# A fused attention and routed feed-forward layer on one core: key tiles cleared on another engine, values of two key tiles in one group, the router's logits in parts, and the last batch's rows in a buffer of their own

## The chip, the cores and the metric

The kernel runs on one core of a Trainium2 chip. The metric is the device time of one execution in microseconds (us). Five engines work side by side, each with its own instruction stream, and meet at semaphores: TensorE (PE; its weight loads stand apart as PEld), VectorE (DVE), ScalarE (ACT), GpSimd (POOL) and SyncE (SP), which here only issues DMAs. TensorE's clock has two levels, 1.2 and 2.4 GHz; the profile gives the granted one as a share, 0.50 or 1.00.

## The reference

x is 8 batches of 1024 tokens with 256 features, in float32. One layer is computed: causal attention with 16 heads of 16 features over the normalised x, then a feed-forward part in which each token goes to 2 of 8 experts.

```python
x = x + attn(layernorm(x))
# attn: qkv = x @ qkv_w + qkv_b; causal softmax(q k^T / 4) v; @ out_w + out_b
x = x + ffn(layernorm(x))
# ffn: r = x / rms(x) / 16 * router_scale; logits = r @ router_w   (8 experts)
#      probs = softmax(logits); the top 2, their weights renormalised, * per_expert_scale
#      sum over the 2 experts of weight * (gelu(x @ g0[e].T) * (x @ g1[e].T)) @ linear[e]
```

## The kernel before

There are two blocks. The first does attention and routing for all batches and scatters each token's normalised row, with its number and weight, into lists by expert in DRAM (`routed`). The second walks over 136 tiles of 128 rows of these lists and adds the experts' results to the output.

*A slot.* The first block is a software pipeline of 64 slots: 8 batches (`b`) times 8 pairs of heads (`s`). Scores are computed twice. In the first pass (`max_scores`, L1183, with the causal mask added by L1186) VectorE takes the maxima of each query's row (`reduce_piece`, L785). In the second (`shifted_scores`, L1196) the keys stand on the rows, the maxima come in as four extra rows of the operands, and ScalarE takes the exponentials (`exps`, L626). GpSimd clears the causal triangle on the diagonal (`mask`, L531), and TensorE multiplies with V (`values`, L1234) into a PSUM bank `OB`. V has 32 columns per head and half, so that four small matmuls stand side by side in the array. A slot has 12 steps (`u`). Step u does a few max pieces of the next slot, exp piece u of this one, and what the table `VALUES_AT` names: the values of one of the 8 key tiles (`kt`; those for 6 and 7 in steps 0 and 1 of the next slot). At u = 3 the finished output is turned (L1242) and normalised on VectorE.

*The ring.* All scores and projections go through three PSUM buffers in fixed rotation (`RING`, `slot_uses`, `count_uses`). A use waits until the one three places before has been read by VectorE or ScalarE. The engines run in program order; no planner is there, the order is written out in tables. The exponentials go to three buffers (`probs[kt % 3]`), and `exps` waits on `s_pv`, the count of value groups done, before it overwrites one.

*Beside the slots* (`beside`) stand, spread over the steps, the next batch's normalisation, its turning (`xturn`, L1093), the query and key units (`qk`, L1125, 4 per batch, each split into a high and a low part by ScalarE at L608 and VectorE at L763 and stored to DRAM by `store_split`), its values (`v`, L1136), and the batch before's output projection (`add`, L1145), second normalisation, turning (`hturn`) and routing. The router's logits (`router_logits`, L1153) are one block of 32 matmuls at slot 6, step 9, for all 8 token tiles; `rank` follows in slot 7. Loops over b = 1 to 6 have one body.

*The start.* VectorE fills the eight key tiles `KT` with zeros and ones (L684 to L687), 20 fills, each waited for before the next. Then it normalises x of batch 0. The start's units run in two halves: turn two pairs of token tiles, two qk units, two v units, then the same for the second half. The staging buffers for a unit are two, one for queries and one for keys, so unit n waits for the stores of unit n - 2. SyncE then loads the rows of the first slots back, and the first scores follow.

*The end.* After the last slot the last batch's output is projected and normalised. `normalise_rows` (L846) writes to `rows[0]`, which the scatters of the batch before (L512, 16 on GpSimd) still read, so VectorE first waits for `s_listed`. Turning, logits, choice, ranks and `place` (from L929) follow, then 16 more scatters, and the second block begins when these have landed.

## Time and profile before

| | us |
|---|---|
| time, median of 3 runs | 2757.57 (2751.3 to 2765.36) |
| the profiled execution | 2756.67 |
| its span, first to last instruction | 2754.9 |
| TensorE busy | 2469.7 (90%) |
| VectorE busy | 1283.5 (47%) |
| ScalarE busy | 946.0 (34%) |
| GpSimd busy | 633.9 (23%) |

Busy time is the union of an engine's instruction times; waiting for a semaphore isn't counted. "Idle before" names what ended an engine's wait. A matmul's end is modelled, so a distance between two starts says more than a duration. The whole span has a mean granted clock of 0.928.

### The profile page before, as it was taken

What the parts mean: (1) busy time and instruction counts of PE and PEld (TensorE: products, weight loads), DVE (VectorE), ACT (ScalarE), POOL (GpSimd) and SP (SyncE); (2) the same over time, 40 slices, a digit from 0 to 9 for tenths busy, and PEclk for the clock granted to TensorE, in tenths of its full rate; (3) what the DMA queues carried; (4) which work ended last, traced back from release to release, by engine and by line L of the source; (5) the groups of instructions that cost most, each with busy time, mean ns of one, the idle gap of its engine ahead of it and who ended that gap; (6) DMA issues with size and microseconds to landing.
All of it is one profiled execution on the core that took longest, in us unless ns stands there. A gap on an engine that the chain in (4) does not pass through costs nothing. (4 is left out here: it accounts for less than half of the span.)

```text
span 2754.9 us, 46385 instructions
## 1 busy us (share of the span) xinstructions
PE 2469.7 (90%) x13728; PEld 1466.1 (53%) x13729; DVE 1283.5 (47%) x2618; ACT 946.0 (34%) x1474; POOL 633.9 (23%) x959
## 2 busy tenths in 40 slices
PE   4788998988998999898998999894699999999998
PEld 2444555555555555555555555553366666666665
DVE  5645656655565565555566456555122212122211
ACT  1243444343443443334344344441122222222222
POOL 0011211231132123113113212314322222222222
PEclk9799999799899889979989998996799999999999
DMA  3322223132133212313312223214222222222222
GB/s 123 85 71 80 52 72 110 42 104 93 41 89 108 65 50 92 114 41 97 101 40 86 89 78 104 59 59 170 56 45 45 44 45 44 45 45 44 44 45 32
DMA packets 122780, 196.18 MB, mean 71 GB/s; under 512 B 14400, under 2 KB 80576, under 8 KB 121824
## 3 DMA queue, kind: packets, MB, share of 16 engines
q1 hardware_dynamic: 94512, 158.92, 19.6%
q0 software_dynamic: 25776, 33.84, 7.3%
q8 instruction: 101, 1.65, 0.3%
q10 hardware_dynamic: 2304, 1.05, 0.1%
q14 instruction: 87, 0.71, 0.1%
HBM read 99.11 MB, written 94.64 MB: 70 GB/s over the span
## 5 line engine op out<-in xcount | busy, mean ns | idle before, releaser
L626 ACT ACTIVATE shared<-ring 128x1024 f32<-128x1024 f32 (+3 forms) x768 | 612.7, 810 | 911.6 <-PE ring L1196 724.1
L785 DVE TENSOR_REDUCE maxima<-ring 128x2 f32<-128x1024 f32 (+3 forms) x768 | 706.6, 952 | 401.4 <-PE ring L1183 281.8
L1183 PE MATMUL ring<-KT,QT 96*128 96x512 f32 (+3 forms) x1536 | 501.9, 424 | 105.7 <-DVE maxima L785 69.6
L531 POOL TENSOR_SCALAR_AFFINE_SELECT shared<-shared 128x256 f32<-128x256 f32 x512 | 208.3, 410 | 1404.6 <-ACT shared L626 1348.5
L1196 PE MATMUL ring<-QT,KT 100*128 100x512 f32 (+3 forms) x1536 | 497.5, 412 | 23.3 <-DVE maxima L785 8.3
L1482 PE MATMUL ring<-shared,xT 128*128 x1088 | 514.8, 596 | 1.2 <-DVE work L1439 0.7
L1234 PE MATMUL OB<-shared,V 128*32 128x256 f32 (+2 forms) x4864 | 418.6, 410 | 15.7 <-POOL shared L531 11.0
L1183 PEld LDWEIGHTS ring<-KT,QT 96*128 96x128 f32 x1536 | 267.9, 206 | 259.4 <-DVE maxima L785 141.9
L1383 POOL DMA_INDIRECT out<-rows x136 | 211.3, 1554 | 597.0 <-DVE rows L1446 575.9
L1196 PEld LDWEIGHTS ring<-QT,KT 100*128 100x128 f32 x1536 | 265.0, 208 | 121.8 <-issue 30.4
L1439 DVE TENSOR_TENSOR work<-work,ring 128x512 f32<-128x512 f32 x136 | 93.5, 687 | 475.0 <-PE ring L1482 475.0
L1482 PEld LDWEIGHTS ring<-shared,xT 128*128 128x128 f32 x1088 | 197.0, 191 | 141.2 <-issue 134.3
L1499 PE MATMUL ring<-shared,work 128*128 x1088 | 257.5, 380 | 0.8 <-ACT work L1412 0.8
L1234 PEld LDWEIGHTS OB<-shared,V 128*32 128x32 f32 x4864 | 138.3, 113 | 213.8 <-issue 127.5
L1412 ACT ACTIVATE work<-OB 128x512 f32<-128x512 f32 x136 | 81.2, 597 | 474.8 <-PE OB L1490 474.8
L1499 PEld LDWEIGHTS ring<-shared,work 128*128 128x128 f32 x1088 | 196.2, 190 | 22.8 <-issue 1.7
L1186 PE MATMUL ring<-later_key,identb 128*128 128x128 bf16 x1024 | 154.7, 235 | 0.0
L1446 DVE TENSOR_SCALAR rows<-ring,rows 128x256 f32<-128x256 f32 x136 | 65.8, 484 | 185.2 <-PE ring L1499 183.8
L512 POOL DMA_INDIRECT routed<-rows,slot_index x128 | 126.6, 989 | 46.7 <-issue 25.6
L1125 PE MATMUL ring<-shared 128*128 128x512 f32 x256 | 122.8, 625 | 2.5 <-ACT shared L598 1.4
L763 DVE SCALAR_TENSOR_TENSOR shared<-ring,qk_bias,shared 128x512 fp32r<-128x512 f32 x64 | 45.1, 746 | 149.7 <-ACT shared L608 149.7
L1402 ACT ACTIVATE xT<-OB 128x256 f32<-128x256 f32 x136 | 52.1, 383 | 157.5 <-PE OB L1472 157.5
(148 smaller groups left out, 1611.8 us busy)
## 6 DMA issues: line engine op xcount, KB each, us to landing
split_qk<-shared SPq DMA_DIRECT2D x96, 512.0 KB, 3.7
QT<-split_qk SPq DMA_DIRECT2D x64, 384.0 KB, 4.0
KT<-split_qk SPq DMA_DIRECT2D x128, 192.0 KB, 4.4
rows<-routed SPq DMA_DIRECT2D x136, 129.0 KB, 2.1
xin<-x SPq DMA_DIRECT2D x16, 512.0 KB, 4.5
shared<-x SPq DMA_DIRECT2D x8, 1024.0 KB, 6.6
out<-shared SPq DMA_DIRECT2D x8, 1024.0 KB, 6.3
shared<-gate_w SPq DMA_DIRECT2D x4, 1024.0 KB, 4.9
```

The lines of the kernel that those rows point to most:

```text
L512: pool.indirect_dma_start(routed[:, :], bass.IndirectOffsetOnAxis(ap=slot_index[k][:, t:t + 1], axis=0), rows[k][:, t, :], None).then_inc( ...
L531: pool.affine_select(out=diagonal, in_=diagonal, compare_op=ALU.is_ge, fill=0.0, base=0, pattern=[[0, 2], [1, P]], channel_multiplier=-1). ...
L626: act.activation(probs[kt % 3][:, :, lo:hi], scores_pair(use.bank, hi - lo), ACT.Exp, scale=float(HD) ** -0.5).then_inc(s_act, 1)
L785: dve.tensor_reduce(maxima[:, :, qt, piece], scores, AX.X, ALU.max).then_inc(s_dve, 1)
L1125: last = pe.matmul(use.bank[:, f * 512:(f + 1) * 512], wqkv[:, c, features], xT_all[:, c, half * 512:(half + 1) * 512], start=(c == 0), st ...
L1183: last = pe.matmul(use.bank[:, j * 512:j * 512 + n], QT[par][0:ROWS, qt * P:(qt + 1) * P], KT[par][j][0:ROWS, lo:hi], start=True, stop=not ...
L1186: last = pe.matmul(use.bank[:, j * 512 + n - P:j * 512 + n], identb[:], later_key[:], start=False, stop=True)
L1196: last = pe.matmul(use.bank[:, j * 512:j * 512 + hi - lo], KT[par][j][0:SCORED, kt * P:(kt + 1) * P], QT[par][0:SCORED, lo:hi], start=True ...
L1234: last = pe.matmul(OB[par][q:q + 32, first * P:end * P], V[par][:, kt, j], tiles, start=(kt == 0), stop=(kt == (7, 6)[half]))
L1383: pool.indirect_dma_start(out_rows[:, :], bass.IndirectOffsetOnAxis(ap=xe[:, r, D:D + 1].bitcast(I32), axis=0), ye[:, r, 0:D], None, bound ...
L1482: last = pe.matmul(gate_banks[r % 2][n][:, 0:HID], xT[:, c, r % 2], w, start=(c == 0), stop=(c == DC - 1))
L1499: last = pe.matmul(down_banks[r % 2][:, 0:D], actT[:, r % 2, c * P:(c + 1) * P], w, start=(c == 0), stop=(c == HC - 1))
```

## The change

The key tiles are filled by GpSimd, after its constants, and a new semaphore `s_keys` tells SyncE and TensorE. In the start, all x pairs are turned first, then come the four qk units, then the four v units. `probs` gets a fourth buffer, which is part of the tile `work`, and the waits on `s_pv` and the masks count by four. The values of key tiles (6, 7), (0, 1), (2, 3), (4, 5) stand together at steps 1, 5, 9 and 11. The logits are computed two token tiles at a time, at steps 6 to 9 of slot 6, each with its own ring use and its own scaling on VectorE. The last batch's first rows buffer is `work` (`last_rows`), and the wait for `s_listed` stands ahead of `place` instead of `normalise_rows`. ScalarE computes one Gelu of one column at the end of the first block. The small tables at the end move out of `work` into `rows[0]`. Of the diff, the context lines and the hunks that only pass `rows`, or a buffer's number, on are left out.

```diff
@@ -127,7 +127,9 @@
+        probs.append(work[:, 0:2])
+        last_rows = [work[:].rearrange("p a n -> p (a n)")[:, 0:NT * ROW].rearrange("p (t n) -> p t n", t=NT), rows[1]]
@@ -191,7 +194,7 @@
-        VALUES_AT = {0: 6, 1: 7, 3: 0, 5: 1, 7: 2, 9: 3, 10: 4, 11: 5}
+        VALUES_AT = {1: (6, 7), 5: (0, 1), 9: (2, 3), 11: (4, 5)}
@@ -228,7 +231,7 @@
-        ROUTER_AT, RANK_AT = (6, 9), (7, 8)
+        LOGITS_AT, RANK_AT = {(6, 6 + m): m for m in range(HALF)}, (7, 8)
@@ -273,8 +276,7 @@
-        first = [use for h in range(2) for use in (("xturn", 2 * h), ("xturn", 2 * h + 1), ("qk", 2 * h),
-                                                   ("qk", 2 * h + 1), ("v", 2 * h), ("v", 2 * h + 1))]
+        first = [(name, n) for name in ("xturn", "qk", "v") for n in range(HALF)]
@@ -287,7 +289,7 @@
-        final += [("logits", 0), ("rank", 0)]
+        final += [("logits", m) for m in range(HALF)] + [("rank", 0)]
@@ -425,7 +427,7 @@
-                sp.wait_ge(s_dconst, 1)
+                sp.wait_ge(s_keys, 1)
@@ -494,6 +496,13 @@
+                for i in range(4):
+                    for j in range(2):
+                        link(pool.memset(KT[i][j][:].bitcast(F32), 0.0))
+                    link(pool.memset(KT[i][0][ROWS:ROWS + 2].bitcast(F32), 1.0))
+                    link(pool.memset(KT[i][1][ROWS:SCORED].bitcast(F32), 1.0))
+                    link(pool.memset(KT[i][1][ROWS:ROWS + 2].bitcast(F32), 0.0))
+                pool.sem_inc(s_keys, 1)
@@ -527,7 +536,7 @@
-                    diagonal = probs[kt % 3][:, :, kt * P:(kt + 1) * P]
+                    diagonal = probs[kt % 4][:, :, kt * P:(kt + 1) * P]
@@ -620,14 +629,13 @@
-                    values_before = kt - 3 if kt >= 3 else (-2, -1, -3)[kt]
-                    act.wait_ge(s_pv, 3 + g * NT + values_before + 1)
+                    act.wait_ge(s_pv, 4 + g * NT + kt - 3)
-                    act.activation(probs[kt % 3][:, :, lo:hi], scores_pair(use.bank, hi - lo),
+                    act.activation(probs[kt % 4][:, :, lo:hi], scores_pair(use.bank, hi - lo),
-                    act.wait_ge(s_pv, 3 + (g + 1) * NT)
+                    act.wait_ge(s_pv, 4 + (g + 1) * NT)
@@ -661,11 +669,10 @@
-                for h in range(2):
-                    for m in (2 * h, 2 * h + 1):
-                        copy_to(xT_all, Use(0, None, None, "xturn", m), m)
-                    for n in (2 * h, 2 * h + 1):
-                        split_high(Use(0, None, None, "qk", n), 0, n)
+                for m in range(HALF):
+                    copy_to(xT_all, Use(0, None, None, "xturn", m), m)
+                for n in range(4):
+                    split_high(Use(0, None, None, "qk", n), 0, n)
@@ -674,17 +681,12 @@
+                act.activation(first_gelu[:], ident[:, 0:1], ACT.Gelu_apprx_tanh)
-                for i in range(4):
-                    for j in range(2):
-                        link(dve.memset(KT[i][j][:].bitcast(F32), 0.0))
-                    link(dve.memset(KT[i][0][ROWS:ROWS + 2].bitcast(F32), 1.0))
-                    link(dve.memset(KT[i][1][ROWS:SCORED].bitcast(F32), 1.0))
-                    link(dve.memset(KT[i][1][ROWS:ROWS + 2].bitcast(F32), 0.0))
@@ -860,11 +862,13 @@
-                def logits(use):
+                def logits(use, m):
+                    tiles = slice(2 * m, 2 * m + 2)
-                    dve.tensor_tensor(R["logits"][:], use.bank[:, 0:NT * E].rearrange("p (t e) -> p e t", e=E),
-                                      over_e(V1["w"]), ALU.mult).then_inc(s_dve, 1)
-                    dve.wait_ge(s_dve, use.taken)
+                    dve.tensor_tensor(R["logits"][:, :, tiles], use.bank[:, 0:2 * E].rearrange("p (t e) -> p e t", e=E),
+                                      V1["w"][:, tiles].unsqueeze(1).to_broadcast([P, E, 2]), ALU.mult).then_inc(s_dve, 1)
+                    if m == HALF - 1:
+                        dve.wait_ge(s_dve, use.taken)
@@ -1013,13 +1017,12 @@
-                for h in range(2):
-                    for t in range(h * HALF, (h + 1) * HALF):
-                        normalise_x(t, Use(0, None, None, "xturn", t // 2 - 1).filled if t >= 2 else None)
-                    for n in (2 * h, 2 * h + 1):
-                        split_low(Use(0, None, None, "qk", n), 0, n)
-                    for m in (2 * h, 2 * h + 1):
-                        add_v_bias(Use(0, None, None, "v", m), 0, m)
+                for t in range(NT):
+                    normalise_x(t, Use(0, None, None, "xturn", t // 2 - 1).filled if t >= 2 else None)
+                for n in range(4):
+                    split_low(Use(0, None, None, "qk", n), 0, n)
+                for m in range(HALF):
+                    add_v_bias(Use(0, None, None, "v", m), 0, m)
@@ -1032,12 +1035,12 @@
-                dve.wait_ge(s_listed, B)
-                    normalise_rows(t)
+                    normalise_rows(t, last_rows)
-                logits(Use(B, None, None, "logits"))
+                for m in range(HALF):
+                    logits(Use(B, None, None, "logits", m), m)
@@ -1047,7 +1050,10 @@
-                    place(B - 1, k)
+                    if k == 0:
+                        dve.wait_ge(s_listed, B)
+                        dve.sem_inc(s_dve_passed, 1)
+                    place(B - 1, k, last_rows)
@@ -1146,11 +1152,12 @@
-                def router_logits(use):
+                def router_logits(use, m):
-                    for t in range(NT):
+                    for r in range(2):
+                        t = 2 * m + r
-                            last = pe.matmul(use.bank[:, t * E:(t + 1) * E], turned_all[:, c, t * P:(t + 1) * P],
+                            last = pe.matmul(use.bank[:, r * E:(r + 1) * E], turned_all[:, c, t * P:(t + 1) * P],
@@ -1268,9 +1275,10 @@
-                    if before and (s, u) == ROUTER_AT:
-                        pe.wait_ge(s_act, Use(b, flags, s, "hturn", HALF - 1).taken)
-                        router_logits(Use(b, flags, s, "logits"))
+                    if before and (s, u) in LOGITS_AT:
+                        m = LOGITS_AT[s, u]
+                        pe.wait_ge(s_act, Use(b, flags, s, "hturn", m).taken)
+                        router_logits(Use(b, flags, s, "logits", m), m)
@@ -1295,8 +1303,7 @@
-                            if u in VALUES_AT:
-                                kt = VALUES_AT[u]
+                            for kt in VALUES_AT.get(u, ()):
@@ -1309,14 +1316,14 @@
-                for h in range(2):
-                    for m in (2 * h, 2 * h + 1):
-                        turn_x(Use(0, None, None, "xturn", m), 0, m)
-                    pe.wait_ge(s_act, Use(0, None, None, "xturn", 2 * h + 1).taken)
-                    for n in (2 * h, 2 * h + 1):
-                        project_split(Use(0, None, None, "qk", n), n)
-                    for m in (2 * h, 2 * h + 1):
-                        project_v(Use(0, None, None, "v", m), m)
+                for m in range(HALF):
+                    turn_x(Use(0, None, None, "xturn", m), 0, m)
+                for n in range(4):
+                    pe.wait_ge(s_act, Use(0, None, None, "xturn", n // 2 * 2 + 1).taken)
+                    project_split(Use(0, None, None, "qk", n), n)
+                for m in range(HALF):
+                    project_v(Use(0, None, None, "v", m), m)
+                pe.wait_ge(s_keys, 1)
@@ -1335,9 +1342,10 @@
-                    turn_h(Use(B, None, None, "hturn", m), m)
-                pe.wait_ge(s_act, Use(B, None, None, "hturn", HALF - 1).taken)
-                router_logits(Use(B, None, None, "logits"))
+                    turn_h(Use(B, None, None, "hturn", m), m, last_rows)
+                for m in range(HALF):
+                    pe.wait_ge(s_act, Use(B, None, None, "hturn", m).taken)
+                    router_logits(Use(B, None, None, "logits", m), m)
```

## Rows read from the trace of the kernel before

**Rows 1.** windows by stage: window, length, engines' busy us, granted clock, DMA share, GB/s

```profile
103.70:1872.00 1768.30, 1600.90 (x10492) 926.37 (x10485) 1037.60 (x2139) 727.25 (x1039) 379.83 (x758) 0.92 0.26 77
1872.00:1947.60 75.60, 20.10 (x101) 18.10 (x99) 32.76 (x110) 5.04 (x9) 36.66 (x40) 0.59 0.51 176
1947.60:2754.90 807.30, 796.22 (x2992) 491.02 (x2992) 159.28 (x272) 201.09 (x409) 211.30 (x136) 0.99 0.28 43
```

**Rows 2.** timeline of the first 84 us: start, us, engine, line, count, [idle before]

```profile
1.08 0.91 DVE L684 MEMSET KT<- 128x1024 f32 x1 [1.08 <-PEq L1533]
...
4.25 0.98 POOL L493 MEMSET V<- 128x512 f32 x2
...
6.08 1.73 SPq L364 DMA_DIRECT2D escale<-expert_scale  x1
...
25.70 2.71 DVE L740 BATCH_NORM_STATS2 n_stats<-xin 128x6 f32<-128x256 f32 x8
...
32.16 0.73 DVE L755 TENSOR_SCALAR xn<-xin,n_moments,n_rstd 128x256 f32<-128x256 f32 x2 [0.34 <-DVE n_rstd L713]
...
36.77 9.89 PE L1125 MATMUL ring<-shared 128*128 128x512 f32 x16 [0.69 <-ACT shared L598]
...
43.26 1.26 ACT L608 ACTIVATE shared<-ring,qk_bias 128x512 fp32r<-128x512 f32 x2 [6.54 <-PE ring L1125]
...
65.61 1.41 DVE L763 SCALAR_TENSOR_TENSOR shared<-ring,qk_bias,shared 128x512 fp32r<-128x512 f32 x2 [2.02 <-ACT shared L608]
...
78.87 4.97 PE L1183 MATMUL ring<-KT,QT 96*128 96x512 f32 x10 [11.20 <-DMA KT<-split_qk]
```

**Rows 3.** DMA view: an early issue (last: us to landing); GB/s, 40 to 80

```profile
escale<-expert_scale SPq DMA_DIRECT2D x1, 4.0 KB, 7.0
...
GB/s 0 0 0 0 0 0 0 352 389 371 387 373 383 375 389 127 0 0 0 0 0 0 0 0 141 373 377 387 377 369 383 391 346 2 74 291 270 238 279 262
```

**Rows 4.** timeline of VectorE in the last batch's routing

```profile
1896.83 2.67 DVE L846 TENSOR_SCALAR rows<-shared,n_moments,n_rstd 128x256 f32<-128x256 f32 x8 [8.78 <-POOLq L579]
...
1916.43 0.22 DVE L929 TENSOR_TENSOR r_work<-r_pick,r_exps 128x64 f32<-128x64 f32 x1
```

**Rows 5.** timeline at the logits; windows of a plain and a slow slot

```profile
717.16 3.74 PE L1153 MATMUL ring<-router,shared 128*128 128x8 f32 x32
...
257.60:279.36 21.76, 19.27 (x148) 10.65 (x146) 12.12 (x18) 10.35 (x16) 3.50 (x9) 1.00 0.16 38
720.75:747.68 26.93, 26.49 (x153) 15.33 (x153) 18.03 (x44) 10.37 (x15) 3.91 (x9) 0.68 0.13 31
721.60:738.60 17.00, 17.00 (x72) 9.49 (x66) 10.56 (x23) 5.38 (x8) 2.69 (x6) 0.50 0.20 49
```

**Rows 6.** TensorE's timeline in the plain slot

```profile
265.35 0.61 PE L1196 MATMUL ring<-QT,KT 100*128 100x384 f32 x2
265.79 0.52 PE L1183 MATMUL ring<-KT,QT 96*128 96x384 f32 x2
...
266.73 0.73 PE L1196 MATMUL ring<-QT,KT 100*128 100x512 f32 x2 [0.29 <-DVE maxima L785]
267.39 1.06 PE L1234 MATMUL OB<-shared,V 128*32 128x512 f32 x8
268.39 0.66 PE L1242 MATMUL ring<-ident,OT 128*128 128x128 f32 x4
...
280.40 0.64 PE L1234 MATMUL OB<-shared,V 128*32 128x256 f32 x8
280.97 0.44 PE L1196 MATMUL ring<-QT,KT 100*128 100x128 f32 x2
```

**Rows 7.** waits in attention: who waits <- releaser: us in total, times, longest

```profile
DVE maxima L785 <- PE ring L1183: 267.6, 58, 7.9
...
PEld OB L1234 <- issue: 126.8, 350, 0.7
...
PE ring L1183 <- DVE maxima L785: 69.6, 134, 3.2
```

More of the change, by code:

```diff
@@ L508, in build_v, with scatter @@
                         .then_inc(s_v, 1)
-                def scatter(t, k):
+                def scatter(t, k, rows=rows):
                     pool.indirect_dma_start(
@@ L924, in ranks, with place @@
                     dve.wait_ge(s_dve, use.taken)
-                def place(b, k):
+                def place(b, k, rows=rows):
                     work = R["work"]
@@ L1109, in turn_attn, with turn_h @@
                     turn(use, lambda r: attn[:, PLACE[2 * m + r]])
-                def turn_h(use, m):
+                def turn_h(use, m, rows=rows):
                     turn(use, lambda r: rows[0][:, 2 * m + r, 0:D])
```

41 lines of the change are left out of this document (21 added, 20 removed).

## The prediction

> **What bounds the kernel now.** I read the table of stages first, then the timelines of the two ends, then one plain attention slot beside a slow one, and the table of waits last. The profiled execution took 2756.67 us, 1.8 us more than its span of 2754.9; the median of the runs shown is 2757.57, 0.9 above it. All sums below are made against the profiled execution, and 0.9 is added at the end.
>
> The stages [rows 1, 2]: 78.9 us before TensorE computes the first score, then attention (the row from 103.7 to 1872 holds nearly all of it: 1768.3 us, TensorE busy 1600.9, VectorE 1037.6), then 75.6 us in which the last batch is routed and TensorE is busy 20.1, then 807.3 us of experts with TensorE busy 796.2. So both ends are latency, attention is a TensorE bound with 167 us of holes, and the experts, which the change doesn't touch except for where small tables lie, stay at 807. The second thing the reader is to see in attention's row is its mean granted clock, 0.92: 16% of the time at the lower of the two levels, 1.2 GHz, the rest at 2.4.
>
> **Part 1, the start.** VectorE spends its first 25.7 us on 20 fills of the key tiles, 0.91 each and 1.19 from start to start, before it looks at x [rows 2]. They go to GpSimd. Then VectorE needs 6.46 us from the first statistics (25.70) to the first normalised tile (32.16). x is asked for ahead of everything else and is there by about 6, so VectorE would be ready at 12.5; but it also waits for nine small loads, the last issued at 6.08 and landing 7.0 later, 13.1 [rows 2, 3]. The first normalised tile is at 13.1 instead of 32.16: 19.1 us earlier.
>
> The order behind it changes too: both halves of x are turned, then all four query/key units, then the values. Before, the last query/key unit was staged at 65.61 + 1.41 = 67.0, since the second half waited behind the first half's values. After: 0.9 to the first transposes, four pairs 1.9 apart, then 13.1 + 0.9 + 3 x 1.9 + 1.1 = 20.8. A unit takes 9.89 / 2 = 4.9 on TensorE from a slow clock, then ScalarE 1.26 and VectorE 1.41 [rows 2]: unit 0 is staged at 28.5. What ends last from here is the stores: 0.5 MB times 12, which the strip of 1 us slices shows running at 370 to 390 GB/s, 8.3 us for two units [rows 3]. The stores run from 29.4 in one piece, if each unit is staged in time: unit 2 must wait for unit 0's stores (33.6) and is staged at 36.3, unit 3 for unit 1's (37.7), staged at 40.4, both ahead of their turn (37.7, 41.9). The stores end at 46.0; before they ended about 73.2 and the first score came at 78.87, 5.7 later. First score: 51.7, a gain of 27.2. Ends: 19 if only the start moves, 30 if the staging also beats the stores I assumed.
>
> The new wait is for GpSimd's clears. GpSimd filled 512 columns in 0.49 [rows 2]; 1024 columns at 0.98, with the 0.27 between linked fills, is 1.25, and 20 of them 25 us, from 5.5 to 30.5. Their readers, SyncE's row loads and TensorE's first scores, wait until 46 for the stores anyway. Behind the fills on GpSimd stands the first building of V, needed later still. The cover is gone only if a fill costs over 2.0 us.
>
> **Part 2, the end of attention.** In the last batch the normalised rows went into a buffer that the scatters of the batch before still read: VectorE sits idle 8.78 us before them [rows 4]. With rows of its own it goes on. Everything to the scatters hangs on this chain (turn, logits, picks, ranks, slots), so it all moves by 8.8. The wait for the old scatters comes back before the slots are placed, but that step began at 1916.43 and would begin at 1907.6, when the old scatters have been over since 1896.8. Logits in four parts start behind the turns instead of behind the last copy: 0.5 more. Gain 9.3; ends 5 and 10. The early Gelu on ScalarE loads its table ahead of the experts, where the load was hidden behind TensorE's first gate matmuls: nothing.
>
> **Part 3, the router's logits in parts.** In seven batches the 32 matmuls of 8 columns stand in one block of 3.74 us, and right behind it the granted clock falls to 0.50, for 17.0 us in the batch shown [rows 5]; the trace has seven such stretches. The slot in which that happens lasts 26.93 at a mean clock of 0.68; a plain slot lasts 21.76 at clock 1.00. Of the 5.2 between them I give 1.1, an estimate, to the rank matmuls and the routing steps that only the second slot has, so 4.1 is the price of the slow stretch: 7 x 4.1 = 29. Four blocks of some 0.9 us between ordinary matmuls should not pull the clock down, but a second fall comes at the loop's branch a slot later, which stays, and the first may find another cause. I take 25; ends 0 and 40 (all of the 5.2 in seven slots is 36). The extra six or so small VectorE steps per batch (0.2 each) fall into waits for TensorE.
>
> **Part 4, values in groups of two key tiles.** This is the largest term and the least sure. Values use 32-column pieces of the array, scores the whole one. A change over costs at both sides. Going in: a pair of 512-column scores ahead of values takes 0.66 from start to start (266.73 to 267.39); at 2.4 GHz 2 x 512 columns are 0.43, and a pair followed by other scores has 0.12 above its columns (384: 265.35 to 265.79), so going in costs 0.10. Coming out: a group of eight lasts 0.57 with 256 columns and 1.00 with 512 [rows 6], a line that leaves 0.14 at no columns. So about 0.25 for each group that is saved: eight groups become four, 1.0 per slot, 64 slots, 64 us at the full clock.
>
> Is it on the path? TensorE is busy 91% in attention, and the transposed output's reader, VectorE, gains besides: the first values no longer stand ahead of it. Against that, scores now come in longer runs with nothing between, and the three ring buffers are freed by VectorE and ScalarE. In a plain slot VectorE is busy 12.1 and ScalarE 10.4 of 21.8 [rows 5], so there is room, and the waits for VectorE visible on TensorE are 69.6 us in all [rows 7]. The fourth buffer of probabilities lets ScalarE run one key tile further, so no exponential waits longer than now. Ends: TensorE's weight loads idle 0.36 at 350 entries, 126.8 us [rows 7]; with 0.14 of coming out it would be 0.5 for each of 255 merges, 129 us gained. The other end is that the waits for VectorE double, 70 us lost. I take 64, what the switches cost by the rows of one slot.
>
> **Sum.** 27.2 + 9.3 + 25 + 64 = 125.5; 2756.67 - 125.5 = 2631.2, with 0.9 2632. I say 2632.
>
> **Rivals.** (a) The grouping gives nothing: what the switches save is waited for at the ring. For: 134 waits for VectorE are there already. Against: VectorE itself was waiting 267.6 us for TensorE's scores in attention [rows 7], so it isn't the slower one. Time: 2632 + 64 = 2696. (b) The clock still falls in the router slots, for another reason: 2632 + 25 = 2657. (c) The grouping gives up to its upper end, since at the low clock a switch costs double and fewer holes also keep the clock up: 2632 - 50 = 2582. (d) Slower: the runs of scores between values wait so often at the ring that TensorE's clock falls in plain slots, which now hold 1.00. The slot with the slow stretch shows the price, 4.1. It decides from 28 slots on: they eat the start, the end and the grouping (36.5 + 64 + 14 us of measurable loss, over 4.1). With 40 of 64 slots: 2757.6 - 100.5 + 164 = 2821. Against it: TensorE was 89% busy in the plain slot at the full clock, and one value group of 2 us between runs is no idle time.
> The Trainium skill speaks for (d) (TensorE: Matmul & The Clock Gate, "A second HAM failure mode: psum-queue depth-cycling"): cycling through PSUM buffers makes TensorE idle briefly between groups, often enough for its clock to swing between both levels, and throughput suffers. The trace so far bears it out only in the slots with other causes; the kernel cycles through its ring now and holds 1.00 in the plain ones, hence its small chance.
> That the change doesn't do what it says I see only in the start: if GpSimd's fills took over 2 us each, the first score would come later than 51.7; at 3 us it is 12 us more, within the range.
>
> **Chances.** All four parts near their value 0.50; (a) 0.18; (b) 0.17; (c) 0.10; (d) 0.05. A difference under 0.5% (14 us) can't be told from none. The forecast, (a), (b) and (c) are faster by more than that, save for 0.01 of (a), in which the ring costs its 70 us on top: 0.94 for faster. (d) gives 0.04 for slower and 0.01 for within 0.5%, which makes 0.02 there. Range 2577 to 2702: from (c) to (a).
>
> **What would show it.** The first score of TensorE near 52 us (part 1); VectorE's rows of the last batch with no wait ahead of them, and the experts beginning 36 plus the attention gain earlier (part 2); no stretch at 0.50 right behind the logits blocks and a router slot near 23 (part 3); a plain slot near 20.8 instead of 21.76, and idle issue time ahead of value weight loads about halved from 126.8 (part 4). I am wrong if the plain slot isn't shorter, if waits of score matmuls for VectorE grow from 69.6 to well over 100, or if the stretches of low clock in plain slots come up.

## The result and the profile after

The changed kernel takes 2719.66 us (median of 4 runs, 2708.57 to 2729.95) where the kernel before, run beside it, takes 2754.44: a ratio of 0.9852, 95% interval [0.9826, 0.9879]. It is faster by 1.5%: 41 us by the ratio, 35 by the two medians, 36 by the two profiled executions. Forecast were 2632 and a range of 2577 to 2702. Of the 125 us forecast, 88 never came, and the forecast was wrong. Its likeliest rival, (a), said 2696; (a) and (b) together would have said 2721.

The table of stages of the changed kernel (window, length, busy time of TensorE, weight loads, VectorE, ScalarE, GpSimd, granted clock, DMA share, GB/s), cut at the first score, at the last batch's routing and at the experts' first matmul:

```profile
0.00:59.09 59.09, 27.36 (x80) 15.72 (x82) 23.89 (x56) 8.73 (x13) 24.59 (x44) 0.96 0.56 189
59.09:1846.20 1787.11, 1558.79 (x10550) 961.23 (x10550) 1063.03 (x2178) 727.05 (x1042) 378.28 (x756) 0.92 0.26 76
1846.20:1914.00 67.80, 18.48 (x106) 16.58 (x107) 33.23 (x116) 6.79 (x12) 38.28 (x44) 0.65 0.60 204
1914.00:2718.40 804.40, 795.84 (x2992) 491.18 (x2992) 159.29 (x272) 199.82 (x408) 211.28 (x136) 0.99 0.27 43
```

The same four stages of the kernel before, cut at its own marks (78.87, 1869.40, 1949.76), last 78.87, 1790.53, 80.36 and 805.14. So the start gave 19.8 us, attention 3.4, the end 12.6 and the experts 0.7, 36.5 in all. In the end VectorE's rows now come without the 8.78 us of waiting of [rows 4]:

```profile
1863.37 0.17 DVE L715 SCALAR_TENSOR_TENSOR n_rstd<-n_newton,n_rstd 128x8 f32<-128x8 f32 x1
1863.57 2.79 DVE L848 TENSOR_SCALAR work<-shared,n_moments,n_rstd 128x256 f32<-128x256 f32 x8
```

The table's second row holds the puzzle. TensorE's busy time in attention fell by 63.4 us (1622.20 before), but attention lasts only 3.4 us less: TensorE now idles 228 us there instead of 168. That 63.4 lies so near part 4's 64 is partly chance: over the loop of slots the low clock also lasts 40 us less (248 instead of 288), and up to half of that, 20 us of busy time by an estimate, is its share.

Where it idles is in the view of waits (who waits <- releaser: us in total, times, longest), over the whole execution:

```profile
PE ring L1190 <- DVE maxima L787: 125.8, 206, 3.2
...
PE ring L1203 <- DVE maxima L787: 16.0, 32, 1.5
PE ring L1099 <- DVE maxima L787: 5.4, 14, 0.4
```

The first row answers to the last one of [rows 7], 69.6 us at 134 times. Fifty-six us of new waits stand against sixty-three of saved work.

The forecast named a test, the plain slot of [rows 5], 21.76 us with TensorE busy 19.27. The same slot in the changed kernel, at the full clock again:

```profile
230.33:252.14 21.81, 18.43 (x147) 10.91 (x145) 12.13 (x18) 10.57 (x15) 3.92 (x11) 1.00 0.15 38
```

TensorE has 0.84 us less to do, near the 1.0 of the forecast, and the slot isn't shorter. Here it is mostly ScalarE that TensorE now waits for (2.05 us ahead of three uses of the ring, against 0.16 us in the kernel before). Over the whole loop the waits for ScalarE stay small, 10.7 us after 4.7, and those for VectorE's maxima go from 86.8 to 153.6.

One loop slot shows how. This is TensorE's timeline at the head of slot 1 of a loop batch in the changed kernel (start, us, engine, line, form, count, [idle before <- releaser]); L1190 computes scores for VectorE's maxima, L1203 scores for ScalarE's exponentials, L1241 values:

```profile
978.75 1.07 PE L1241 MATMUL OB<-shared,V 128*32 128x256 f32 x16
979.75 1.22 PE L1190 MATMUL ring<-KT,QT 96*128 96x512 f32 x4
980.80 0.63 PE L1203 MATMUL ring<-QT,KT 100*128 100x512 f32 x2
983.15 0.73 PE L1190 MATMUL ring<-KT,QT 96*128 96x512 f32 x2 [1.72 <-DVE maxima L787]
984.28 0.73 PE L1190 MATMUL ring<-KT,QT 96*128 96x512 f32 x2 [0.40 <-DVE maxima L787]
```

and the same place in e4, the changed kernel with the values spread again:

```profile
1000.88 1.20 PE L1190 MATMUL ring<-KT,QT 96*128 96x512 f32 x4
1001.92 0.64 PE L1203 MATMUL ring<-QT,KT 100*128 100x512 f32 x2
1002.59 0.43 PE L1241 MATMUL OB<-shared,V 128*32 128x128 f32 x8
1003.28 0.73 PE L1190 MATMUL ring<-KT,QT 96*128 96x512 f32 x2 [0.26 <-DVE maxima L787]
1004.41 0.72 PE L1190 MATMUL ring<-KT,QT 96*128 96x512 f32 x2 [0.40 <-DVE maxima L787]
```

What VectorE does meanwhile in the changed kernel:

```profile
981.11 0.64 DVE L715 SCALAR_TENSOR_TENSOR n_rstd<-n_newton,n_rstd 128x8 f32<-128x8 f32 x1
981.87 2.35 DVE L787 TENSOR_REDUCE maxima<-ring 128x2 f32<-128x1024 f32 x2
```

VectorE takes 1.2 us for a 2x512 piece, TensorE 0.52 to compute one (two pieces of two matmuls, 979.75 to 980.80). At the head of a slot four such pieces come in a row, and here VectorE is still at the last small step of the next batch's first norm, which ends at 981.75. With spread values TensorE does those of key tile 6 at 1002.59, behind step 0, while a bank comes free. With grouped ones they wait for those of key tile 7 and come behind step 1, after the pieces they used to cover, and TensorE stands still for 1.72. On the mean of batches 1 to 7 slot 1 (from one transpose of the maxima, L1179, to the next) takes 27.0 us instead of e4's 24.3, and 3.9 us of it are at the low clock instead of none.

### The profile page after: what moved, and what is told of

It is laid out like the page before. It is cut to its first block and busy times, and to the rows that moved or that the text cites. A ratio compares the mean times of both kernels' runs of the same rounds, so it can differ in the third digit from the quotient of the medians.

```text
span 2718.4 us, 46449 instructions
## 1 busy us (share of the span) xinstructions
PE 2400.5 (88%) x13728; PEld 1484.7 (55%) x13729; DVE 1279.4 (47%) x2622; ACT 942.4 (35%) x1475; POOL 652.4 (24%) x979
## 5 line engine op out<-in xcount | busy, mean ns | idle before, releaser
L634 ACT ACTIVATE shared<-ring 128x1024 f32<-128x1024 f32 (+2 forms) x576 | 504.9, 882 | 632.0 <-PE ring L1203 595.3
L1190 PE MATMUL ring<-KT,QT 96*128 96x512 f32 (+3 forms) x1536 | 497.9, 418 | 153.3 <-DVE maxima L787 125.8
L1203 PE MATMUL ring<-QT,KT 100*128 100x512 f32 (+3 forms) x1536 | 471.1, 401 | 35.5 <-DVE maxima L787 16.0
L1190 PEld LDWEIGHTS ring<-KT,QT 96*128 96x128 f32 x1536 | 261.9, 203 | 322.1 <-DVE maxima L787 209.0
L540 POOL TENSOR_SCALAR_AFFINE_SELECT shared<-shared 128x256 f32<-128x256 f32 x384 | 157.1, 409 | 1038.2 <-ACT shared L634 1033.0
L1203 PEld LDWEIGHTS ring<-QT,KT 100*128 100x128 f32 x1536 | 260.0, 205 | 103.5 <-DVE maxima L787 35.0
L1241 PE MATMUL OB<-shared,V 128*32 128x256 f32 (+2 forms) x3840 | 297.2, 410 | 6.6 <-POOL shared L540 5.7
L634 ACT ACTIVATE work<-ring 128x256 f32<-128x256 f32 (+1 forms) x192 | 114.4, 596 | 255.5 <-PE ring L1203 255.4
L1241 PEld LDWEIGHTS OB<-shared,V 128*32 128x32 f32 x3840 | 113.8, 114 | 161.0 <-issue 102.3
L540 POOL TENSOR_SCALAR_AFFINE_SELECT work<-work 128x256 f32<-128x256 f32 x128 | 52.3, 408 | 359.4 <-ACT work L634 359.0
L521 POOL DMA_INDIRECT routed<-rows,slot_index x120 | 117.8, 982 | 24.5 <-issue 22.3
```

Source lines behind the costliest of these rows:

```text
L521: pool.indirect_dma_start(routed[:, :], bass.IndirectOffsetOnAxis(ap=slot_index[k][:, t:t + 1], axis=0), rows[k][:, t, :], None).then_inc( ...
L540: pool.affine_select(out=diagonal, in_=diagonal, compare_op=ALU.is_ge, fill=0.0, base=0, pattern=[[0, 2], [1, P]], channel_multiplier=-1). ...
L634: act.activation(probs[kt % 4][:, :, lo:hi], scores_pair(use.bank, hi - lo), ACT.Exp, scale=float(HD) ** -0.5).then_inc(s_act, 1)
L1190: last = pe.matmul(use.bank[:, j * 512:j * 512 + n], QT[par][0:ROWS, qt * P:(qt + 1) * P], KT[par][j][0:ROWS, lo:hi], start=True, stop=not ...
L1203: last = pe.matmul(use.bank[:, j * 512:j * 512 + hi - lo], KT[par][j][0:SCORED, kt * P:(kt + 1) * P], QT[par][0:SCORED, lo:hi], start=True ...
L1241: last = pe.matmul(OB[par][q:q + 32, first * P:end * P], V[par][:, kt, j], tiles, start=(kt == 0), stop=(kt == (7, 6)[half]))
```

## The experiments

Each ran beside the kernel before. A "slot" is a head pair; "loop" sums run from the first to the last transpose of the maxima, 63 slots, TensorE's idle time being the length less its busy time.

### The parts one by one

e1_four_buffers is the kernel before with only the fourth buffer of probabilities:

```diff
+        probs.append(work[:, 0:2])
-                    values_before = kt - 3 if kt >= 3 else (-2, -1, -3)[kt]
-                    act.wait_ge(s_pv, 3 + g * NT + values_before + 1)
+                    act.wait_ge(s_pv, 4 + g * NT + kt - 3)
```

> The kernel before with nothing but the fourth buffer of exponentials (values spread over eight steps as before). Theory R (ring: what TensorE saves it waits for at the three PSUM buffers): ScalarE's waits for value groups (187 us before) go, but ScalarE isn't what ends the slots, so the time stays within 8 us of before. Rival P (the fourth buffer in another tile is what counts): over 15 us faster.

2767.39 us, ratio 1.0012 [0.9993, 1.0030]. The fourth buffer by itself does nothing.

e2_four_grouped adds the grouping to it, `VALUES_AT = {1: (6, 7), 5: (0, 1), 9: (2, 3), 11: (4, 5)}`:

> The kernel before with four buffers and the values in groups of two key tiles; start, end and logits as before. Theory R: TensorE's busy time falls by about 60 us and its waits for VectorE's maxima rise from 70 to about 125 us, the time moves by less than 12 us. The prediction's theory (switches are on the path and something else in the changed kernel ate the gain): 50 to 70 us faster.

2760.45 us, 0.9987 [0.9965, 1.0010], 7 us under e1. The waits at the ring's maxima pieces went from 69.5 to 116.2 us. The loops of e1 and e2:

```profile
92.83:1857.97 1765.14, 1596.37 (x10367) 927.31 (x10368) 1037.63 (x2098) 719.56 (x1025) 372.56 (x743) 0.92 0.25 76
89.07:1842.34 1753.27, 1544.53 (x10368) 954.90 (x10369) 1037.01 (x2098) 715.76 (x1025) 372.27 (x743) 0.92 0.25 77
```

This pair is the cleanest, since the low clock lasts equally long in both (298 and 297 us). Grouping took 51.8 us of work off TensorE, and 40.0 of them came back as idle time.

e3_logits_parts is the kernel before with only the router's logits in four blocks:

```diff
-        ROUTER_AT, RANK_AT = (6, 9), (7, 8)
+        LOGITS_AT, RANK_AT = {(6, 6 + m): m for m in range(HALF)}, (7, 8)
```

> The kernel before with nothing but the logits in four parts. Prediction's theory: the 17 us stretches at the low clock behind the logits go and 20 to 30 us are gained. Rival L: the stretches get shorter but the slot is held by VectorE, whose routing steps fill it, and the time moves by less than 8 us.

2758.40 us, 1.0001 [0.9970, 1.0032]. The forecast's price can be read in the router slot. Windows of that slot, before in [rows 5] (26.93 us at 0.68), in e3:

```profile
724.53:750.24 25.71, 22.34 (x153) 12.34 (x152) 18.11 (x44) 10.37 (x15) 4.50 (x11) 0.87 0.13 33
```

and two lines of TensorE's timeline inside it:

```profile
732.30 0.73 PE L1187 MATMUL ring<-KT,QT 96*128 96x512 f32 x2 [0.93 <-DVE maxima L785]
...
736.03 1.22 PE L1200 MATMUL ring<-QT,KT 100*128 100x512 f32 x2 [1.51 <-DVE maxima L785]
```

The blocks in parts (716.96, 720.14, 721.51, 723.62) no longer pull the clock down, as forecast. But now VectorE holds the slot: it is busy 18.1 of 25.7 us, and its picking and counting stand ahead of the maxima. At the full clock TensorE reaches the ring earlier and waits (0.93, 1.51), and at the second of those waits the clock falls all the same, for 6.8 us from 734.5. TensorE's busy time fell by 4.15 us, the forecast's 4.1; the slot's length by 1.22. Seven slots make 8.5 us, which this run's interval of about 9 to either side can't tell from nothing. In the changed kernel itself three router slots last 27.14, 27.64 and 26.73 us, no less than before, where the forecast's sign was 23.

e4_after_spread is the changed kernel with the values back at eight steps, `{0: (6,), 1: (7,), 3: (0,), 5: (1,), 7: (2,), 9: (3,), 10: (4,), 11: (5,)}`:

> The changed kernel with the values spread over eight steps again (0: 6, 1: 7, 3: 0, 5: 1, 7: 2, 9: 3, 10: 4, 11: 5), all else as changed. Theory R: the same time as the changed kernel within 12 us, since grouping is worth about nothing. If grouping costs time here, this is faster than 2705; if it is worth the predicted 64, this is at about 2780.

2737.27 us, 0.9901 [0.9869, 0.9933]. So start, end and logits together are worth 27 us, and the grouping inside the changed kernel 0.5% (0.9852 against 0.9901), 13 us, where 64 were forecast.

### VectorE out of the way

If the ring takes the gain back, it should come out when VectorE frees its banks sooner. In e5 and e6 the maxima look at the first half of each piece's columns, in e9 and e10 at 32 columns (the rest is left out; TensorE's work is the same):

```diff
-                    scores = scores_pair(use.bank, n)
+                    scores = scores_pair(use.bank, n // 2)     # e5, e6; 32 in e9, e10
```

> The changed kernel with VectorE's maxima taken over the first half of each piece's columns only; the other half of the score columns is computed by TensorE and never looked at. VectorE is freed of roughly half of its maxima time. Theory R (the four saved changes between scores and values are real on TensorE, but its score matmuls then wait for VectorE to free the ring): with VectorE this quick those waits, 125.5 us in the changed kernel, fall under 50, and this kernel beats e6_half_max_spread by about 50 to 64 us (2% or more of the whole). Rival S (the change over costs next to nothing, the 0.25 us of the forecast was mis-read): it beats e6 by no more than the 13 to 17 us that the grouping brings with the whole maxima. Rival E (ScalarE's exponentials free the ring late): the grouping's gain stays small and the waits for ScalarE on TensorE grow past 100 us.

> As e5_half_max_grouped (maxima over half of each piece's columns, the other half left out), but with the values of single key tiles spread over eight steps as in the kernel before. Theory R: the slower of the two by 50 to 64 us; its waits for VectorE at the ring are near nothing, and so is what it gains over e4_after_spread beyond the 71.5 us of waits that e4 shows. Rival S: within 17 us of e5.

> The changed kernel with VectorE's maxima taken over the first 32 columns of each piece; the other score columns are computed by TensorE and never looked at. Halving the maxima took 190 us off, and grouping was then worth 27 us instead of the 13 with whole maxima, but TensorE still showed 109 us of waits for maxima with grouped values (e5) and 37 with spread ones (e6). Theory R (a saved change between scores and values is worth 0.25 us on TensorE, and the ring gives half or more of it back as waits for VectorE): with these waits nearly gone in both, this kernel beats e10_32col_spread by 45 to 65 us. Theory S2 (a saved change is worth 0.10 us and no more, e5's 27 us over 256 changes): 20 to 30 us.

> As e9_32col_grouped (maxima over 32 columns of each piece, the others left out), with the values of single key tiles at eight steps as in the kernel before. Waits of TensorE for the maxima near nothing. Against e6, 2559 us: 10 to 30 us less, since e6 had 37 us of such waits. Theory R: 45 to 65 us slower than e9; theory S2: 20 to 30.

Loop sums of the profiled executions, spread against grouped values:

| maxima over | kernel | median us | loop us | TensorE busy | idle | low clock, us |
|---|---|---|---|---|---|---|
| all columns | e4, spread | 2737.3 | 1771.6 | 1596.8 | 174.9 | 294 |
| all columns | after, grouped | 2719.7 | 1750.0 | 1526.2 | 223.8 | 248 |
| half | e6, spread | 2558.8 | 1593.4 | 1488.5 | 104.9 | 143 |
| half | e5, grouped | 2532.1 | 1560.3 | 1436.2 | 124.1 | 109 |
| 32 columns | e10, spread | 2510.7 | 1532.8 | 1440.5 | 92.3 | 82 |
| 32 columns | e9, grouped | 2487.4 | 1515.2 | 1405.0 | 110.1 | 92 |

Two things. First, halving VectorE's maxima took 188 us off the grouped kernel, though VectorE is busy only 59% of attention: it decides the pace in bursts. In the loop 100 us of this are idle time of TensorE, and 90 are busy time, some 70 of which go with the low clock (109 us instead of 248) by the estimate below. Second, grouping is worth 27 us (ratios 0.9261 to 0.9168) with half the maxima and 23 us (0.9109 to 0.9012) with hardly any, twice the 13 of whole maxima but not the 45 to 65 that theory R gave in its strong form (e10 itself came 48 us below e6, where 10 to 30 were expected). The strong form falls; so does a plain "the change over costs 0.10 us", since in every pair TensorE's busy time falls by more than the kernel gains, and its idle time rises. To compare busy times, the low clock must be taken off. If TensorE is busy all through it, each us of it adds half a us of busy time, an estimate (in the router slot of e3, 10.3 us less of it went with 4.15 us less, 0.40). So reckoned the busy time fell by 70.5 - 23 = 47 us with all columns, by 52.3 - 17 = 35 with half and by 35.5 + 5 = 40 with 32. Over 63 x 4 merges that is 0.19, 0.14 and 0.16 each. With e1 and e2, where nothing has to be taken off, it is 0.21. All are somewhat below the 0.25 of the forecast.

With VectorE nearly gone the ring's other reader takes its place: in the loop TensorE waits 30.4 us for ScalarE in e9 and 6.9 in e10, and for the maxima 22.4 and 6.5. TensorE's timeline in the last slot of the first batch of e9:

```profile
241.85 0.66 PE L1249 MATMUL ring<-ident,OT 128*128 128x128 f32 x4 [0.46 <-ACT OT L639]
...
244.92 1.92 PE L1241 MATMUL OB<-shared,V 128*32 128x512 f32 x20
246.78 0.62 PE L1190 MATMUL ring<-KT,QT 96*128 96x384 f32 x2
...
250.22 0.62 PE L1203 MATMUL ring<-QT,KT 100*128 100x384 f32 x2 [0.72 <-ACT work L634]
```

and the same slot's values in e10, which has none of these three waits:

```profile
241.22 1.07 PE L1241 MATMUL OB<-shared,V 128*32 128x512 f32 x8
242.22 0.66 PE L1249 MATMUL ring<-ident,OT 128*128 128x128 f32 x4
...
245.29 1.06 PE L1241 MATMUL OB<-shared,V 128*32 128x256 f32 x12
246.29 0.62 PE L1190 MATMUL ring<-KT,QT 96*128 96x384 f32 x2
```

The merged group takes 1.86 us from start to start, the two single ones 1.00 each: 0.14 saved behind the values, in each slot of this kind. Yet the slot lasts 19.41 us in e9 and 18.87 in e10.

### It is the place of a group that counts

I summed TensorE's idle time ahead of each of the twelve maxima pieces (numbered from 0) over the 63 slots. In e4 it is 20 us ahead of pieces 2 and 3, and 0 ahead of piece 6; in the changed kernel 44 and 35. Piece 6 takes the bank that piece 5 had, three uses before, and the values of key tile 0 used to stand between them.

e8_group3 puts 6 and 7 apart again, `{0: (6,), 1: (7,), 5: (0, 1), 9: (2, 3), 11: (4, 5)}`:

> The changed kernel with the two values of the slot before (key tiles 6 and 7) apart again, at the first two steps, and the other six in three groups of two. Theory R: VectorE's maxima pieces get through the ring at more even distances at the slot's start, where the changed kernel shows slots 0 and 1 longer by 3 us than before; waits for VectorE at the ring go from 125.5 to about 100 and the time is 0 to 10 us below the changed kernel's. Rival S (only the number of groups counts, at 0.05 us each): one more group per slot, 64 in all, 3 us slower. Theory of the forecast (0.25 us per group): 16 us slower.

2722.97 us, 0.9859 [0.9837, 0.9880]: the same as the changed kernel with one merge less. Undoing 6 with 7 costs nothing (pieces 2 and 3: 25 us instead of 44).

e11_even_maxima deals the maxima pieces out evenly, and e12_norm_early the small steps that slot 1 waited for:

```diff
-        SCORED_BY = (2, 4, 5, 6, 8, 9, 11, 12, 12, 12, 12, 12)
+        SCORED_BY = (1, 3, 4, 6, 7, 9, 10, 12, 12, 12, 12, 12)     # e11
-        OUTPUT_AT, SHIFTED_AT, FIRST_NORM_AT = 3, 9, 5
+        OUTPUT_AT, SHIFTED_AT, FIRST_NORM_AT = 3, 9, 3             # e12
```

> The changed kernel with the pieces of the maxima at one and two per step in turn, so (1, 3, 4, 6, 7, 9, 10, 12), instead of two at the first step. Theory R: TensorE meets the ring with VectorE less far behind; waits for the maxima fall from 125 + 179 us (TensorE and its weight loads) by 20 to 60 us, and the time is 10 to 30 us below the changed kernel's 2720. Rival (the waits only move to other steps, since VectorE's total between two ring turns is what counts): within 8 us of it.

> The changed kernel with the next batch's first norm spread on VectorE over nine steps of slot 0 instead of seven (from step 3 on). In the trace of the changed kernel the last eleven small steps of this norm run 976.16 to 981.87, ahead of the first maxima of slot 1, and TensorE waits 1.72 us for them; that slot is 2.7 us longer than with spread values. Theory N (this chain is what slot 1 waits for): slot 1 goes from 27.0 to 25.5 or less and seven batches give 7 to 14 us. Rival: slot 0, with more in its middle, grows by as much, and nothing changes.

e11: 2760.95 us, 0.9997 [0.9974, 1.0019], 41 us slower than the changed kernel, where 10 to 30 us less were expected. Waits for the maxima fell (153.6 to 124.7 us in the loop), but 42 us of idle time came up ahead of the transposes of the output, which now take the bank of a maxima piece. Ahead of the exponentials' scores at steps 0 and 5 it went from 8 to 54 us. At step 5 they wait for VectorE's splits (26.0 us). At step 0 they wait for no bank but mostly for the DMA that brings the maxima's rows (27.5 us instead of 7.1), since one piece of cover ahead of them is gone. Evening out one reader's uses took cover away from the other waits.

e12: 2718.30 us, 0.9855 [0.9827, 0.9883]. Slot 1 went from 27.0 to 24.6 us with no low clock, as theory N said. Slots 0, 2 and 4 grew by 0.7, 1.0 and 1.8, with the low clock in slot 4 (5.5 us instead of 1.5), while slots 3, 5 and 6 shrank by 0.7, 0.7 and 1.4. The 7 to 14 us expected didn't show: alone it can't be told from nothing.

Then two tables that put values back ahead of piece 6:

```diff
-        VALUES_AT = {1: (6, 7), 5: (0, 1), 9: (2, 3), 11: (4, 5)}
+        VALUES_AT = {0: (6, 7), 3: (0,), 5: (1,), 9: (2, 3), 11: (4, 5)}               # e15
+        VALUES_AT = {0: (6,), 1: (7,), 3: (0,), 5: (1,), 9: (2, 3), 11: (4, 5)}        # e16
```

> The changed kernel with values of key tiles 6 and 7 together at step 0, 0 alone at step 3, 1 alone at step 5, and (2, 3), (4, 5) together at steps 9 and 11: five groups per slot instead of four or eight. Theory R, placement: idle ahead of piece 6 falls from 35 us to near 5 and ahead of pieces 2 and 3 from 44 to about 25, some 45 us in all, against one more change per slot, 63 x 0.2 = 13: 20 to 30 us below the changed kernel, about 2692. Rival (whatever TensorE saves, the ring takes back, wherever the values stand): 2715 to 2725. Rival W (step 0's values need the exponentials of the slot before, which ScalarE has only just made): waits for ScalarE there and a time above 2720.

> As e15_fill_c with key tiles 6 and 7 apart, at steps 0 and 1, as before the change: six groups per slot. Theory R, placement: the idle ahead of pieces 2, 3 and 6 goes back to the 20 us of spread values, against two more changes per slot, 25 us: 15 to 30 us below the changed kernel. Rival: between the changed kernel and e4 (spread), 2725 to 2735.

e15: 2740.84 us, 0.9922 [0.9904, 0.9941]. Ahead of pieces 2, 3 and 6 the idle time fell to 4 us in all, yet rival W came: ahead of the values it rose from 6 to 25 us (they need the last exponentials of the slot before, and GpSimd's masks on them), piece 4 waits 19 instead of 7, and 340 us of the loop are at the low clock instead of 248. e16: 2712.40 us, 0.9805 [0.9780, 0.9831], 9 us under e13, the changed kernel run beside it, with two merges fewer. That is less than the 15 to 30 expected, though the intervals don't meet. The waits of its maxima pieces are back at the level of spread values, 71.5 in e4 (the profiled execution is the slowest of the five, 2722.27, so it shows the waits, not the gain):

```profile
PE ring L1190 <- DVE maxima L787: 72.3, 123, 3.2
```

e17_best has e16's table with the late fills (below) and e12's early norm; e18_seven_groups also parts key tiles 2 and 3, `7: (2,), 9: (3,)`:

> The table of e16 (key tiles 6, 7, 0 and 1 alone, (2, 3) and (4, 5) together), with the fills of the key tiles held back as in e14 and the first norm spread over nine steps as in e12. If the three add up: 2712 less 2 to 4 for the fills and less 1 to 6 for the norm, 2702 to 2709. Rival T (savings of a few us a batch are lost where the slow stretches take other places): 2708 to 2716, not told from e16.

> As e17_best with key tiles 2 and 3 apart, at steps 7 and 9: only (4, 5) together. By the price of a change on TensorE, 0.15 to 0.25 us, 64 of them make it 10 to 16 us slower than e17, 2715 to 2722; if the ring takes that merge back, like those of 6 with 7 and 0 with 1, it is within 4 us of e17 or faster.

e17: 2696.31 us (2689.46 to 2711.16, 6 runs), 0.9764 [0.9732, 0.9795], faster than both kernels: 67 us under the one before, 0.9% under the changed one, and below both ranges expected. e18: 2736.42 us, 0.9898 [0.9864, 0.9933]. One merge, 40 us, where 10 to 16 or under 4 were expected. The window of the loop in e17:

```profile
68.09:1792.09 1724.00, 1547.93 (x10368) 923.67 (x10369) 1034.53 (x2119) 717.65 (x1025) 372.60 (x743) 0.93 0.26 78
```

and in e18:

```profile
67.32:1837.09 1769.77, 1586.08 (x10367) 929.40 (x10368) 1032.12 (x2119) 721.40 (x1025) 371.50 (x742) 0.92 0.25 76
```

The loop is 45.8 us longer, 38.2 of it busy time and 7.6 idle. The low clock lasts 288 us instead of 245, half of which is 21.5; the rest of the busy time, 16.7, is 63 x 0.27: the forecast's price of a change over, and here nothing takes it back, since no maxima piece waits behind that group. It isn't the number of merges, then. Those of 2 with 3 and 4 with 5 (the latter not taken apart) stand at steps 9 and 11, behind the last maxima piece; those of 6 with 7 and 0 with 1 took away the work that covered a bank. How much a late merge is worth stays open: e4 and e16 differ by both late ones and by 26 us (0.9901 and 0.9805), less than the 40 of one alone here. More than half of the 40 goes with the clock, and why it follows so far isn't settled. Nor did any run change the length of the ring.

### The start

The first normalised tile came at 14.26 and the first score at 59.09, forecast 13.1 and 51.7. VectorE's timeline of the start in the changed kernel:

```profile
10.51 0.90 DVE L704 TENSOR_SCALAR n_newton<-n_var 128x8 int32<-128x8 int32 x1
11.44 0.98 DVE L707 TENSOR_SCALAR n_rstd<-n_newton 128x8 int32<-128x8 int32 x1
12.45 0.17 DVE L710 TENSOR_TENSOR n_newton<-n_rstd 128x8 f32<-128x8 f32 x1
...
20.00 1.87 DVE L757 TENSOR_SCALAR xn<-xin,n_moments,n_rstd 128x256 f32<-128x256 f32 x2 [1.21 <-PE ring L1108]
```

and two of GpSimd's fills beside it:

```profile
10.42 1.97 POOL L501 MEMSET KT<- 128x1024 f32 x2
```

The four TENSOR_SCALARs on 8 elements that meet one of GpSimd's fills each end within 0.04 us of that fill's end: they take from 0.33 us, begun near the end, to 0.98, a whole fill. Those on 256 elements are longer too; one on a single element keeps 0.15. TENSOR_TENSOR and SCALAR_TENSOR_TENSOR on small tiles keep their 0.17. The Trainium skill (SBUF — State Buffer, "Who interferes with whom") says that copies, casts and `tensor_scalar` may enter a mode of VectorE that contends with GpSimd for a shared port pair, and that `tensor_tensor` has no such mode; by that rule, the trace agrees (0.90 and 0.98 against 0.17). e7_late_clear holds the fills back:

```diff
+                pool.wait_ge(s_xn, NT)
+                pool.sem_inc(s_pool_passed, 1)
                 for i in range(4):
                     for j in range(2):
                         link(pool.memset(KT[i][j][:].bitcast(F32), 0.0))
```

> The changed kernel with GpSimd's fills of the key tiles held back until VectorE has normalised the eight tiles of x. Theory P (VectorE's tensor_scalar instructions and GpSimd's fills can't run beside each other, which stretched the start): the tensor_scalar rows of the start are back at 0.17 and 0.36 to 0.73 us each instead of 0.90 and 1.45 to 1.87, pairs of tiles follow each other 2.0 us apart instead of 3.1, the fills, 25 us from about 20, end near 45, and the first score comes at 52 to 55 instead of 59.1: 4 to 7 us faster than the changed kernel. Rival L (the loads of x or of the weights set that pace): the rows stay as they are and the time is the same. Rival Q (the fills, now later, hold up the key rows): first score later than 59.

Its rows:

```profile
10.04 0.17 DVE L706 TENSOR_SCALAR n_newton<-n_var 128x8 int32<-128x8 int32 x1
10.25 0.17 DVE L709 TENSOR_SCALAR n_rstd<-n_newton 128x8 int32<-128x8 int32 x1
...
16.21 0.74 DVE L759 TENSOR_SCALAR xn<-xin,n_moments,n_rstd 128x256 f32<-128x256 f32 x2 [1.21 <-PE ring L1110]
...
52.63 4.94 PE L1192 MATMUL ring<-KT,QT 96*128 96x512 f32 x10 [8.43 <-issue]
```

Theory P holds for the start: 0.17 again, pairs of tiles 1.95 apart instead of 3.1, the fills over by 39.1, and the first score at 52.63, 0.9 from the forecast's 51.7. But the time was 2722.04 us, 0.9860 [0.9845, 0.9875], no better than the changed kernel, where 4 to 7 us less were expected. Hence the two side by side:

> The changed kernel itself once more, beside the three others of this job: 2710 to 2730 us, ratio 0.985. Theory T (attention's time depends on where TensorE's slow stretches fall, which differs from run to run by some us per batch): its single times spread over 15 us or more again, and the loop's batches that settle do so at the same length as in the others with logits in parts, 228.6 us with 34 us of low clock.

> The fills of the key tiles held back until the eight tiles of x are normalised, as e7. Theory P (the start's 6.5 us are kept): 5 to 7 us below e13. Rival T (the slow stretch at the start of attention ends at nearly the same time whenever the first score comes: 84.6 in e7 against 81.4 us in the changed kernel, and the gain is 4.3 us by the end of slot 0): 0 to 4 us below e13, not told from nothing.

e13 2721.75 us, 0.9857 [0.9837, 0.9878]; e14 2719.29, 0.9857 [0.9833, 0.9880]. A gain of 6.5 us at the first score isn't seen at the end. Part of it goes at once: the slow stretch at the start of attention ends at 84.5 us in e7 and 81.3 in the changed kernel, so e7 does more of slot 0 at the low clock, and at the next transpose it leads by 4.3 (90.79 against 95.13). The rest, 4 us, is less than the runs of one kernel differ by. The single times of e14 go from 2706.76 to 2726.64; those of e13 lay within 2 us of each other, so the spread expected of it didn't come there.

## Why the forecast was wrong, step by step

- **Part 1, the start (27.2 forecast, 19.8 measured).** The sum nearly held: with the fills out of the way the first score came at 52.63. One of its steps didn't: the first normalised tile was to wait for small loads until 13.1, and in e7 it starts at 12.26 without a wait. The term missing was what GpSimd's fills do to VectorE's TENSOR_SCALAR, 6.5 us. The cover was asked only of the fills' readers, and not of the engine that works beside them. GpSimd's fills were over at 25.8, earlier than the 30.5 reckoned.
- **Part 2, the end (9.3 forecast, 12.6 measured).** VectorE's rows follow the norm with no idle time, so the 8.78 went. TensorE found a higher clock (0.65 against 0.60) and was busy 2.6 us less, which I hadn't counted; that this is the rest of the gain is likely but not shown. Within the ends of 5 and 10 it wasn't.
- **Part 3, logits in parts (25 forecast, 0 within 9 by e3, 8.5 by the slot).** The clock no longer fell at the blocks. The price was mis-sized: of the 5.2 us between a plain and a router slot [rows 5], 4.1 were given to the clock and 1.1 to the routing. With 10.3 of the 17.1 us of low clock gone, e3's slot was only 1.2 shorter, and 4.0 stayed. VectorE, busy 18.0 us there and 12.1 in the plain slot, holds the slot as soon as TensorE gets faster. Both numbers stood in the rows. How much of the 4.0 belongs to the 6.8 us of low clock that are left isn't shown.
- **Part 4, the grouping (64 forecast, 13 measured).** The price of a change over was nearly right: 0.14 to 0.21 us in four pairs of kernels, 0.27 in e17 against e18, for 0.25. That it lies on the path was the step that failed, and its argument: "VectorE itself was waiting 267.6 us for TensorE's scores", so it isn't the slower one. Both can wait for each other in one slot, at different places. The sum over attention said who has time in all, not who has it at the head of a slot, where four pieces cost VectorE 4.7 us and TensorE 2.1. The test named in the forecast, waits for VectorE growing from 69.6 to well over 100, came out against it (125.8), and so did the plain slot (21.81 for 21.76). The idle issue time ahead of the values' weight loads, which was to halve, fell from 126.8 to 105.9.
- **The rivals.** (a) came nearly whole and (b) too, for a reason that it left unnamed: the clock still fell in the router slots, at ring waits. The range reached to each alone, as if they excluded each other. Both have to do with VectorE at the ring, and together they give 2721. That this lies within 1 us of the measured time is partly luck, since the start brought 7 us less and the end 3 more than reckoned.

## What to carry to other kernels

Where two engines share a ring of buffers, look for who waits at the ring piece by piece, in one slot, before believing sums over a stage: an engine busy 59% of the time can hold the other up in many slots. Work that stands between two uses of a short ring is cover; merge it for fewer switches only where the trace shows no wait behind it (two late merges were worth 26 us, e16 against e4; undoing the two early ones was worth 9). When a fill or copy is moved to an idle engine, ask what it does to the instructions of the engine next to it, and not only who reads its result.

## What the runs showed of the hardware

- VectorE's TENSOR_SCALAR on 8 elements per partition went from 0.17 us to as much as 0.98 beside GpSimd's MEMSETs of 1024 columns, and in all four cases ended with the MEMSET. On one element it stayed at 0.15 beside such a MEMSET. Such a fill costs GpSimd 0.95 us on 2 partitions as on 128 (0.98).
- In some kernels that differ, loop batches come out at like lengths. With the logits in parts it was 228.5 to 228.8 us in four batches of e3 (spread values), 228.7 in three of e12 and 228.7 and 228.6 in two of e8 (grouped), each with 34 us of low clock; before and in e1 it was 231.1 to 232.2 in eight, with 44 to 48. The changed kernel itself shows no such length: its last five loop batches last 228.2 to 234.3. A saving of a us or two per batch might vanish in this. No run here takes it apart, and it stays open.
